# One 8-byte scatter for weight and count, and an adjacency turned inside layer 0's dense product

**Profile.** The page is one execution under the profiler, slowest core; times in us unless marked ns, Lnnn a source line. Parts: engine busy times, 40 slices in busy tenths (PEclk is TensorE's granted clock), DMA queues, the critical chain, the costliest instruction groups (busy, mean ns, idle before and its releaser), DMA issues. The chain is left out here.

```text
span 3935.6 us, 60375 instructions
## 1 busy us (share of the span) xinstructions
PE 3106.5 (79%) x15568; PEld 1819.6 (46%) x15569; DVE 2268.4 (58%) x5491; ACT 1448.2 (37%) x3059; POOL 2075.4 (53%) x2094
## 2 busy tenths in 40 slices
PE   4579967799885876687778857769775799999998
PEld 2134424677663433386634335644333444444544
DVE  7674324588888965555799856689667401202204
ACT  0160001688884644331056634036444502302203
POOL 3777777777768777604777762767773000000000
PEclk9799988899997987777989978979886899999999
DMA  9857621567673334365711114954453231231320
GB/s 402 298 176 287 232 67 63 142 139 139 133 199 94 105 106 138 103 260 155 210 25 27 27 22 140 294 178 138 126 179 102 74 100 60 93 101 52 101 81 33
DMA packets 321432, 531.38 MB, mean 135 GB/s; under 512 B 140575, under 2 KB 204664, under 8 KB 317556
## 3 DMA queue, kind: packets, MB, share of 16 engines
q1 hardware_dynamic: 206233, 309.28, 26.4%
q0 software_dynamic: 80624, 130.79, 12.3%
q10 hardware_dynamic: 34381, 89.16, 6.0%
HBM read 410.68 MB, written 121.87 MB: 135 GB/s over the span
## 5 line engine op out<-in xcount | busy, mean ns | idle before, releaser
L1121 PE MATMUL ps<-shared_sb,onehot 128*128 128x264 f32 (+1 forms) x1600 | 578.4, 468 | 156.2 <-DVE accum L2179 151.2
L1393 ACT ACTIVATE onehot<-iota,drel 128x128 f32<-128x128 f32 x1248 | 381.6, 388 | 773.1 <-PE ps L1121 439.4
L1181 PE MATMUL ps<-score_sb,shared_sb 128*128 128x512 f16 (+1 forms) x3150 | 629.4, 361 | 20.7 <-DVE shared_sb L2211 20.2
L2179 DVE TENSOR_TENSOR accum<-accum,ps 128x264 f32 (+1 forms) x1248 | 525.7, 421 | 8.6 <-DVE accum L2179 4.1
L732 POOL TENSOR_SCALAR onehot<-iota,carry_d 98x512 bf16<-98x512 f32 x28 | 43.6, 1564 | 904.6 <-PE ps L1198 804.8
L705 POOL DMA_INDIRECT t_w<-early_sb x391 | 406.1, 1039 | 168.0 <-issue 96.6
L1121 PEld LDWEIGHTS ps<-shared_sb,onehot 128*128 128x128 f32 x1600 | 285.4, 213 | 447.2 <-issue 215.2
L1181 PEld LDWEIGHTS ps<-score_sb,shared_sb 128*128 128x128 bf16 x3150 | 298.6, 99 | 343.7 <-DVE shared_sb L2211 14.7
L722 POOL DMA_INDIRECT t_adj<-counts,early_sb x391 | 383.0, 980 | 122.3 <-issue 118.2
L751 POOL DMA_INDIRECT shared_sb<-table,src_x x360 | 340.9, 947 | 113.7 <-issue 100.1
L2434 DVE TENSOR_TENSOR accum<-accum,ps 128x1024 f32<-128x1024 f32 (+1 forms) x21 | 23.2, 1107 | 484.2 <-PE ps L1198 484.0
(11 more groups left out here) (421 smaller groups left out, 5663.1 us busy)
## 6 DMA issues: line engine op xcount, KB each, us to landing
score_sb<-t_adj SPq DMA_DIRECT2D x105, 640.0 KB, 3.9
accum<-t_hot SPq DMA_DIRECT2D x208, 256.0 KB
t_w<-onehot ACTq DMA_DIRECT2D x13, 3200.0 KB
t_hot<-shared_sb SPq DMA_DIRECT2D x104, 256.0 KB
t_adj<-onehot ACTq DMA_DIRECT2D x35, 640.0 KB, 6.9
shared_sb<-t_adj SPq DMA_DIRECT2D x35, 640.0 KB, 9.1
resid_sb<-t_w SPq DMA_DIRECT2D x12, 1600.0 KB
accum<-t_hi SPq DMA_DIRECT2D x104, 128.0 KB
```

What stands on the lines that cost most here:

```text
L1121: pe.matmul(ps[:, RING[(HU * h + u) % len(RING)], 0:w], onehot[:, h % 2 * HU + u, :], around[g][place(g, i, h)][:, u, 0:w], start=True, st ...
L1181: mm = pe.matmul(ps[:, 2 * (i % 3) + f, 0:w], h_gin[:, t, m, f * P:(f + 1) * P], ring["gin"][:, at % HOLD, c, 0:w], start=(t == 0 and m == ...
L1393: last = act.activation(onehot[:, h % 2 * HU + u, :], iota[:, 0:P], ACT.Abs, bias=drel[:, bass.ds(step + u, 1)], scale=-1.0)
L2179: dve.tensor_tensor(to, to, bank.unsqueeze(1), ALU.add).then_inc(step_acc, 1)
```

**Timings so far.**

| | before |
|---|---|
| time, median of 3 runs (lowest to highest) | 3934.55 us (3934.31 to 3940.4) |
| profiled execution: time, span in the profile | 3937.4 us, 3935.6 us |
| TensorE matmul / weight load busy | 3106.5 us (79%) / 1819.6 us (46%) |
| VectorE busy | 2268.4 us (58%) |
| ScalarE busy | 1448.2 us (37%) |
| GpSimd busy | 2075.4 us (53%) |
| moved from and to HBM | 410.68 MB read, 121.87 MB written |

**Task.**

```python
edge_index = jnp.stack([src, dst])
x = layernorm(x + L0(x, src, dst, edge_weight))        # GraphConv
x = layernorm(x + L1(x, edge_attr_3, edge_index))      # attention, 8 heads, messages gathered per edge
x = layernorm(x + L2(x, edge_index))                   # GCN, then two attention convolutions, 4 heads
x = layernorm(x + L3(x, src, dst))                     # three GIN convolutions

# L0 (edge_row = src, edge_col = dst)
neigh = segment_sum(edge_weight[:, None] * x[edge_col], edge_row, 3125)
out = x @ weight[:256] + neigh @ weight[256:] + bias
# GCN and GIN: unweighted sums over the edges
segment_sum(h[src], dst, 3125)
```

**Modification.** One scatter now writes a cell of 8 bytes: the weight as float32, and beside it the count as a float16. `t_w` doubles, the zeros written into it and the rows read from it too. The second scatter, the zeroing of `t_adj` and the index arithmetic for it go. Each row tile is loaded in two halves of the columns. Before each of its 13 blocks the dense product turns the block's counts (128 x 128, by a matmul with a float16 identity) into PSUM banks 6 and 7; ScalarE copies them to float16 in SBUF and stores `t_adj` from there, four stores for a pair of row tiles. The product's own banks go from 8 to 6. The first block of the adjacency that GCN and GIN read is loaded with 256 columns in place of 512. Before GpSimd, ScalarE, SP and VectorE go on to work that uses the staging buffers, they wait for the last store. The diff, cut:

```diff
@@ -46,17 +46,17 @@
 L0H = 4
 QUADS = ET // L0H
 FIRST = 44
-LOOPED = 35
 BATCHES = [2, 2, 4] + [8] * 11 + [2]
 START = [sum(BATCHES[:n]) for n in range(len(BATCHES) + 1)]
 WIDE = 8 * 36
-Z_ROW = ACELLS // (LOOPED * P)
 WT = NT + 1
 BLOCKS = 13
 PAIRS = WT // 2
 W_ZERO = 1280
 PIECES = WT // 2
 W_GROUP = 8
+HALF_W = 12 * P
+STAGED = [range(0, 6), range(6, 12), range(12, 18), range(18, NT)]
 QU = 4
 AK = 2 * 32 + 3 * 4
 NACC = 4
...
@@ -203,7 +205,9 @@
         neigh_t = flat_a[:, 0:NT * D].rearrange("p (t c n) -> p t c n", t=NT, c=DC)
         neigh_w = flat_a[:, 0:2 * NP].rearrange("p (c n) -> p c n", c=DC)
 
-        w_ring = [score_sb[:, NT * GW:NT * GW + NP], shared_sb[:, 0:NP], resid_sb[:, 0:NP], resid_sb[:, NP:2 * NP]]
+        w_ring = [resid_sb[:, 0:2 * HALF_W], shared_sb[:, 0:2 * HALF_W], resid_sb[:, 2 * HALF_W:2 * NP], score_sb[:, NT * GW:NT * GW + 2 * (NP - HALF_W)]]
+        w_cells = [buf.rearrange("p (c v) -> p c v", v=2) for buf in w_ring]
+        w_counts = [buf.bitcast(F16).rearrange("p (c v) -> p c v", v=4) for buf in w_ring]
         zeros = flat_o[:, 704:704 + W_ZERO]
         ew_q = shared_sb[0:EQ, 0:EB * P].rearrange("p (b e) -> p b e", b=EB)
         values = flat_a[:, 2048:2832].bitcast(BF16).rearrange("p (j v) -> p j v", v=4)
...
@@ -270,7 +275,7 @@
         t_hot = dram("t_hot", (S // QU, P, 2 * QU * P), BF16)
         t_resid = dram("t_resid", (NP, D))
         t_aside = dram("t_aside", (len(ASIDE) * HU * P, D))
-        t_w = dram("t_w", (WT * P * NP, 1))
+        t_w = dram("t_w", (WT * P * NP, 2))
         t_attr = dram("t_attr", (S, 12 * P), BF16)
 
 
...
@@ -503,20 +514,23 @@
                 sp.wait_ge(done("w_landed"), quads)
                 sp.sem_inc(done("sp_go"), 1)
 
-            for t in range(WT):
-                rows_t = EQ if t == NT else P
-                if t == 1:
-                    sp.wait_ge(*count("same_dve", QUADS))
-                    sp.wait_ge(*count("key_used", QUADS))
-                if t == 2:
-                    sp.wait_ge(*count("w_summed", QUADS))
-                if t >= 4:
-                    sp.wait_ge(*count("w_out", BLOCKS * (t // 2 - 1)))
-                if t < NT:
-                    complete(t)
-                else:
-                    sp.wait_ge(*count("w_landed", QUADS))
-                sp.dma_start(w_ring[t % 4][0:rows_t, :], w_rows[t * P:t * P + rows_t, :]).then_inc(w_in[t % 4], 16)
+            sp.wait_ge(*count("same_dve", QUADS))
+            sp.wait_ge(*count("key_used", QUADS))
+            sp.wait_ge(*count("w_summed", QUADS))
+            for i in range(PAIRS):
+                for half in range(2):
+                    now = slice(2 * HALF_W, 2 * NP) if half else slice(0, 2 * HALF_W)
+                    if i > 0:
+                        sp.wait_ge(*count("w_out", BLOCKS * i if half else BLOCKS * (i - 1) + BLOCKS // 2))
+                    for t in (2 * i, 2 * i + 1):
+                        rows_t = EQ if t == NT else P
+                        if half == 0:
+                            if t < NT:
+                                complete(t)
+                            else:
+                                sp.wait_ge(*count("w_landed", QUADS))
+                        r = 2 * half + t % 2
+                        sp.dma_start(w_ring[r][0:rows_t, :], w_rows[t * P:t * P + rows_t, now]).then_inc(w_in[r], 16)
 
             def score_rows(k):
 
...
@@ -602,7 +616,8 @@
                     n, g = (j % 2, j // 2) if into == "gin" and j < 2 * GRP else (j // GRP, j % GRP)
                     if at >= HOLD:
                         sp.wait_ge(adj_used, at - HOLD + 1)
-                    put(ring[into][:, at % HOLD, :, :].rearrange("p c w -> p (c w)"), adj_view[SEQ[n], g], adj_in[at % HOLD])
+                    w = 2 * P if SEQ[n] == NC - 1 else CW
+                    put(ring[into][:, at % HOLD, :, 0:w], adj_view[SEQ[n], g][:, :, 0:w], adj_in[at % HOLD])
 
             def own_rows(k):
 
...
@@ -701,26 +717,16 @@
                         pool.sem_inc(done("pool_go"), 1)
                     pool.wait_ge(*count("w_summed", j // L0H + 1))
                     if n >= 2 * NACC:
-                        pool.wait_ge(*written(0, n - 2 * NACC))
-                    pool.indirect_dma_start(t_w, bass.IndirectOffsetOnAxis(ap=w_x[:, j:j + 1], axis=0), w_sum[:, j:j + 1],
+                        pool.wait_ge(*written(n - 2 * NACC))
+                    pool.indirect_dma_start(t_w, bass.IndirectOffsetOnAxis(ap=w_x[:, j:j + 1], axis=0), w_pair[:, j, :],
                                             None).then_inc((moved + gath)[n % (2 * NACC)], 16)
                     if n >= 2 * NACC and quads_by[n - 2 * NACC] > quads_by[n - 2 * NACC - 1]:
                         pool.sem_inc(done("w_landed"), quads_by[n - 2 * NACC] - quads_by[n - 2 * NACC - 1])
                 for n in range(EDGES_T - 2 * NACC, EDGES_T):
-                    pool.wait_ge(*written(0, n))
+                    pool.wait_ge(*written(n))
                 pool.sem_inc(done("w_landed"), QUADS - quads_by[EDGES_T - 2 * NACC - 1])
 
             weight_sums()
-
-            def adjacency():
-
-                pool.wait_ge(*count("adj_zero", 16 * LOOPED))
-                pool.wait_ge(*count("counts", 1))
-                for j in range(EDGES_T):
-                    if j >= 2 * NACC:
-                        pool.wait_ge(*written(1, j - 2 * NACC))
-                    pool.indirect_dma_start(t_adj, bass.IndirectOffsetOnAxis(ap=adj_x[:, j:j + 1], axis=0), counts[:, j:j + 1],
-                                            None).then_inc((moved + gath)[j % (2 * NACC)], 16)
 
             def carry_ends(name, ready):
 
...
@@ -795,9 +801,7 @@
                             pool.indirect_dma_start(x_rows[n % (RG[1] // HU)][:, u, :], None, table[1],
                                                     bass.IndirectOffsetOnAxis(ap=src_x[:, n * HU + u:n * HU + u + 1], axis=0)).then_inc(gath[c % NACC], 16)
 
-            adjacency()
-            for u in range(2 * NACC):
-                pool.wait_ge((moved + gath)[u], counts_at[u])
+            adjacency_kept(pool)
             pool.memset(early_sb[:, :].rearrange("p (u w) -> p u w", w=GW)[:, :, D + 8:D + 9], 1.0).then_inc(done("early_one"), 1)
             gathers(0, table[0], D, "table0", 16)
             carry_ends("gcn", (step_mm, RS + S))
...
@@ -867,22 +870,40 @@
             pe.wait_ge(*count("pre", 1))
             pe.wait_ge(*count("steps_ev", 1))
 
+            def counts_turned(i, n):
+
+                u = BLOCKS * i + n
+                if u >= 2:
+                    pe.wait_ge(*count("adj_staged", u - 1))
+                for v in range(2 * n, min(2 * n + 2, NT)):
+                    at = v % 12 * P if v < 24 else 12 * P
+                    for t in (2 * i, 2 * i + 1):
+                        k = EQ if t == NT else P
+                        to = v % 2 * 2 * P + t % 2 * P
+                        mm = pe.matmul(ps[:, 6 + u % 2, to:to + k], w_counts[2 * (n // (BLOCKS // 2) > 0) + t % 2][0:k, at:at + P, 2], ident_h[0:k, 0:k],
+                                       start=True, stop=True)
+                mm.then_inc(done("adj_turned"), 1)
+
             def pair_product(i):
 
-                for t in (2 * i, 2 * i + 1):
-                    pe.wait_ge(w_in[t % 4], 16 * (t // 4 + 1))
                 if i == PAIRS - 1:
                     pe.wait_ge(*count("x_carry", 16))
                 for n in range(BLOCKS):
+                    h = int(n >= BLOCKS // 2)
+                    if n % (BLOCKS // 2) == 0 and n < BLOCKS - 1:
+                        for r in range(2):
+                            pe.wait_ge(w_in[2 * h + r], 16 * (i + 1))
+                    counts_turned(i, n)
                     m = BLOCKS * i + n
                     f, now = block_of(n)
-                    if m >= 8:
-                        pe.wait_ge(*count("w_sum", m - 7))
+                    from_half = slice(now.start - h * HALF_W, now.stop - h * HALF_W)
+                    if m >= 6:
+                        pe.wait_ge(*count("w_sum", m - 5))
                     for half in range(DC) if f is None else (f,):
                         at = half * P if f is None else 0
                         for t in (2 * i, 2 * i + 1):
                             lhs = x_carry[:, half * P:half * P + P] if t == NT else hrows[:, t, half * P:half * P + P]
-                            mm = pe.matmul(ps[:, m % 8, at:at + now.stop - now.start], lhs, w_ring[t % 4][0:EQ if t == NT else P, now],
+                            mm = pe.matmul(ps[:, m % 6, at:at + now.stop - now.start], lhs, w_cells[2 * h + t % 2][0:EQ if t == NT else P, from_half, 0],
                                            start=(t == 2 * i), stop=(t == 2 * i + 1))
                     mm.then_inc(done("w_out"), 1)
 
...
@@ -1314,8 +1336,8 @@
                 act.sem_inc(hot_kept[h], 16)
 
             act.wait_ge(*count("zeroed", 1))
```

(121 more changed lines are left out.)

**Effect.** Slower: a run takes 1.4% more time than it did.

The changed kernel takes 3990.07 us (median of 6 runs, 3982.73 to 3993.39) against 3934.43 us for the kernel before on the same chip: a ratio of 1.0136, 95% interval 1.0123 to 1.0149. It is slower by 56 us. The profiled span went from 3935.6 to 3986.4 us.

What follows compares the result with a forecast made beforehand. The prediction took the path through zeroing, ScalarE's comparisons and the dense product as the bound: +83 us at the product's end, less 20 for edge scores and 5 for adjacency loads, gives +58, near 3990 us, range 3920 to 4045.

Steps and rivals of the forecast that it cites:

- Late start: Ahead of the dense product: doubled zeroing holds ScalarE until near 275 us, so comparisons and product start some 90 us later.
- Length of the product: Dense product: 23 us for 56 matmuls plus 4.4 us for fifty turns a pair; thirteen pairs take 356 us.
- two terms that were too large: Dense product, per pair of row tiles: matmuls at 23 us and turns of counts at 4.4 us.
- GpSimd's 500 us: Second scatter taken off GpSimd: little expected at the end, as only 64 gathers may run before edge scores finish.
- ring of 96: Gathers before aggregation: 96 take 125 us, so already full at 1247 us; 320 gathers remain before and after the change.
- The 20 us that the prediction took for the edge scores: Edge scores, freed of the scatter: lose 20 of the 55 us that ScalarE waits for t_hot.
- The shorter loads of the adjacency: Loads of the adjacency, shorter after the change: give back 5 us.
- The other side: Zeroing uses idle transfer capacity, product still ends near 664 us, edge scores gain 40 us: 3900 us; faster 0.18.

**Why the prediction was right.**

**The main cause.** The dense product of layer 0 starts 88 us later (397 against 308 us), because the zeros written ahead of the key comparisons have doubled: with `t_w`'s zeros written twice and `t_adj`'s begun later, and nothing else changed, the kernel before started its product at 394.4 us. That late start alone ended the product only 13 us later. In the changed kernel it cannot catch up: the product takes 356 us as before, but TensorE, which stood idle in 64 of them, nearly all waiting for the scatter, is now idle in 11; turns and longer work on the wider cells fill the rest. So it ends 88 us later (752 against 664 us). The edge scores give back about 27 us, and 10 more come back in small pieces further on; the kernel ends 51 us later in the profile and 56 in the median.

**Late start, as forecast.** The prediction let the doubled zeroing hold ScalarE until 275 us and the comparisons, and with them the product, come 90 us later. ScalarE began at 268 us, the product at 397 against 308. It named only the wait, though. With all comparisons of the changed kernel on VectorE, the product's start came back by 36 us of 88, its end by 35, and the kernel took 3957 us. That the rest stayed is most likely due to slow key loads while zeros occupy the transfer engines (share 0.93 to 1.02 from 50 to 300 us in that run): VectorE waited 92.5 us for keys in all, against 44.5 in the kernel before. VectorE's added comparisons are in the rest too. The Trainium skill, DMA: Bandwidth & Descriptors, section "Issuing engines are not separate DMA queues", says that transfers started by different engines run on the same 16 engines and interleave; the trace agrees: in the run with all comparisons on VectorE, key loads issued by SP kept it waiting 82 us between 100 and 300 us, and for most of that time ScalarE's zeros were in flight.

**Length of the product: right number, by luck.** The prediction gave a pair of row tiles 23 us for its 56 matmuls and 4.4 us for 50 turns, and nothing for loading rows of twice the bytes: 299 and 57 us for 13 pairs, 356 in all. It took 355, but made up otherwise. With the old 4-byte cells, a late start and `t_adj`'s zeros moved out of the way, the product took 282 us, 21.7 a pair. In the changed kernel without the turns of the last twelve pairs it took 328: TensorE stood idle 22 us, where it waits for row loads (transfer shares of 0.96 to 1.00 between 450 and 600 us), and was busy 23 us longer. This cost of the 8-byte cells was left out of the sum. The turns add only the last 27 us, less than half of the 57: with them TensorE is busy 345 in place of 306 us, 39 more, but 11 of the 22 idle us are gone. One missing term of 46 us and two terms that were too large, by 17 and by 30 us, cancel.

Over the 88 us at the product's end this reads, in the order in which the runs add the parts: 13 for the late start alone (677 against 664), 42 for reading 8-byte cells (719), 33 for turning (752, of which 6 come from that run's product having started 6 us earlier). In another order the parts would differ, for the slack is shared: before, the product had 74 us to spare against the scatter (356 - 282), and the late start alone cost little because of them. Loads or turns alone, from the old start at 308 us, would also have ended before 664 us (308 + 328 = 636); that is worked out and not shown. In the 42 are also the loads in halves, ScalarE's copies and stores, and slower matmuls, median 612 ns against 592; no run separates these.

**GpSimd's 500 us are worth little, as forecast.** The prediction held that layer 1's gathers gain nothing when GpSimd is free to begin them early, because only 64 may run before the edge scores end and their ring of 96 is full at the aggregation's start. The kernel before with its count scatter left out was 33 us faster: 28 us from undisturbed edge scores, 3 or 4 in the aggregation, none of the 84 us that a lead of 64 gathers would be at 1.3 us each. ScalarE's wait for the `t_hot` stores fell from 57.1 to 28.5 us in the changed kernel. The 20 us that the prediction took for the edge scores was somewhat low; the change won some 27.

**The shorter loads of the adjacency** were given 5 us by the prediction. The matmuls of GCN's aggregation take 59 us in both kernels, so nothing shows there; the GIN stretch is 3 us shorter. No run isolated these.

**The other side.** The prediction's strongest way to a faster kernel, 3900 us, assumed that the zeroing would fill idle transfer capacity after 100 us and that the product would still end with the scatter. It did fill it, and the scatter did end as early as before (last start 602.6 against 604.4 us); the product could not follow, since its comparisons waited for keys and ScalarE.

**What to carry to other kernels.**

Work taken off an engine that waits for others later is worth only what it disturbed: ask where the freed engine will wait next, here 332 us for the edge scores. When a transfer is widened, count every stage that moves the wider cells (filling, scattering, reading) and every engine that stands behind the filling in its own queue; the scatter itself cost the same. Slack can be spent once: by itself a start 86 us late cost 13 us at the product's end, because 74 us of waiting took up the rest; once wider loads and turns had filled that waiting, starting 36 us earlier ended the product 35 us earlier.

**What was not expected of the hardware.**

A scatter of 128 cells takes GpSimd the same time for 8 bytes a cell as for 4 (median 958 and 960 ns), and the last of 391 starts within 2 us of where it did (602.6 and 604.4 us), though the transfer engines are at a share of 1.02 for 100 us of that time.

With 4 of every 8 bytes read as the moving operand, a float32 matmul of 512 columns took little longer: median 612 ns against 592. No run isolates the reading. The transfers beside it hardly explain it: with 4-byte cells TensorE made 130 matmuls in 50 us at a transfer share of 0.83 (the kernel without the count scatter, 400 to 450 us) as at 0.72 (the kernel with zeros written twice and `t_adj`'s begun later, 450 to 500 us). The Trainium skill, SBUF — State Buffer, section "Door 1: The DMA port swizzle", states that consecutive accesses to the same 16-byte line get full bandwidth if at least two hit each line, which 8-byte cells just do; the 3% here agree with that nearly, not exactly.

A late queue changes who collides: with zeros written twice in the kernel before, 35 zeroing transfers of `t_adj` that used to be spread over 167 us (273.7 to 441.0 us) left within 79 us, and TensorE waited 45 us for the first row tile. With them moved later it waited 4.9 us.
